# Turning the first stacks by halves of the heads in a fused convolution-attention kernel

### What is the reference?

```python
q = _hyperbolic_linear(h_ball, q_w).reshape(B, T, H, hd).transpose(0, 2, 1, 3)
k = _hyperbolic_linear(h_ball, k_w).reshape(B, T, H, hd).transpose(0, 2, 1, 3)
q2 = jnp.sum(q * q, axis=-1)
k2 = jnp.sum(k * k, axis=-1)
qk = jnp.einsum('bhqd,bhkd->bhqk', q, k)
attn = -(q2[..., :, None] + k2[..., None, :] - 2.0 * qk) / math.sqrt(hd)
attn = jnp.where(causal, attn, -jnp.inf)
attn = jax.nn.softmax(attn, axis=-1)
```

### What was edited?

The eight turns of pairs 0 and 1 in the first item become sixteen, each with four heads (128x512). The halves with heads 0 to 3 of both pairs come first and count on a new semaphore `turned_first`; those with heads 4 to 7 follow and count on `turned0` and `turned1`. In the first item the scores of round 0 wait for `turned_first` alone, and those of round 1 for `turned0` and `turned1`. The stacks of pairs 2 and 3 wait for both. Items 1 to 3 are as before.

```diff
-                for pr in range(PAIRS):
+                def first_turns():
+                    for hg in range(2):
+                        heads = slice(4 * hg, 4 * hg + 4)
+                        for pr in range(2):
+                            if hg == 0:
+                                sp.wait_ge(S["stack_x"], pr + 1)
+                                sp.wait_ge(S["stack_dup"], pr + 1)
+                            for t in (2 * pr, 2 * pr + 1):
+                                for side in range(2):
+                                    sp.dma_start_transpose(qkT[:, side, heads, t * P:(t + 1) * P],
+                                                           stack[:, pr, side, t % 2, heads, :, :].rearrange("p h g d -> p (h g d)")).then_inc(
+                                                               S[("turned_first", f"turned{pr}")[hg]], 16)
+
+                first_turns()
+                for pr in range(2, PAIRS):
                     turn(0, pr)
...
                 def attention(b, nb):
-                    for slot in range(2):
-                        pe.wait_ge(S[f"turned{slot}"], b * 128 + 64)
+                    if isinstance(b, int) and b == 0:
+                        pe.wait_ge(S["turned_first"], 128)
+                    else:
+                        for slot in range(2):
+                            pe.wait_ge(S[f"turned{slot}"], b * 128 + 64)
...
+                        if (r, kb) == (1, 0) and isinstance(b, int) and b == 0:
+                            for slot in range(2):
+                                pe.wait_ge(S[f"turned{slot}"], 64)
...
                     if pr >= 2 or not isinstance(b, int) or b > 0:
                         act.wait_ge(S[f"turned{pr % 2}"], b * 128 + pr // 2 * 64)
+                    if pr >= 2 and isinstance(b, int) and b == 0:
+                        act.wait_ge(S["turned_first"], 128)
```

More of the change, by code:

```diff
@@ L744, in token_block @@
                  "hsq_done", "h_full", "hT_hi", "hT_lo", "qkv_full", "qk_copied", "v_copied", "gsq_done", "fac_done",
-                 "scaled", "squared", "summed", "stack_hi", "stack_dup", "stack_lo", "stack_x", "turned0", "turned1",
+                 "scaled", "squared", "summed", "stack_hi", "stack_dup", "stack_lo", "stack_x", "turned_first", "turned0", "turned1",
                  "score_full", "exp_done", "av_step", "inv_done", "attn_done", "aT_hi", "aT_lo",
```

### What does the profiler show before the change?

The page is one execution under the profiler, slowest core; times in us unless marked ns, Lnnn a source line. Parts: engine busy times, 40 slices in busy tenths (PEclk is TensorE's granted clock), DMA queues, the critical chain, the costliest instruction groups (busy, mean ns, idle before and its releaser), DMA issues. The chain is left out here.

```text
span 1515.0 us, 27634 instructions
## 1 busy us (share of the span) xinstructions
PE 1203.6 (79%) x9325; PEld 814.1 (54%) x9326; DVE 772.1 (51%) x1458; ACT 691.1 (46%) x1318; POOL 491.2 (32%) x411
## 2 busy tenths in 40 slices
PE   3979987834898699779887985440999999999992
PEld 2546655622334434433443343440788888888882
DVE  4856765534555756565656354651354444444541
ACT  3565443425668557756675642230323323233221
POOL 3889997010600240040000000575123223232231
PEclk9999999967899999999999997555999999999996
DMA  5757899832800540081006005999334343343426
GB/s 167 179 128 194 208 210 220 163 97 42 181 1 1 113 138 1 1 150 47 1 7 132 1 8 146 248 254 230 68 54 52 46 55 47 50 56 42 55 35 228
DMA packets 330995, 153.67 MB, mean 101 GB/s; under 512 B 282144, under 2 KB 318240, under 8 KB 330784
## 3 DMA queue, kind: packets, MB, share of 16 engines
q1 hardware_dynamic: 297376, 94.84, 30.9%
q0 software_dynamic: 25184, 56.64, 16.2%
q10 hardware_dynamic: 8352, 1.08, 0.5%
HBM read 38.66 MB, written 50.67 MB: 59 GB/s over the span
## 5 line engine op out<-in xcount | busy, mean ns | idle before, releaser
L2097 ACT ACTIVATE moe_hid<-moe_hbank,moe_b1T 128x256 f32<-128x256 f32 x312 | 130.3, 471 | 265.5 <-PE moe_hbank L2054 265.5
L2054 PE MATMUL moe_hbank<-moe_xT,l_w1T 128*128 128x256 f16 x1872 | 212.2, 274 | 42.4 <-DMA moe_xT<-rows_scratch 41.0
L2033 POOL DMA_INDIRECT acc_scratch<-moe_y,moe_meta x78 | 121.9, 1563 | 312.0 <-DVE moe_y L2124 289.4
L2054 PEld LDWEIGHTS moe_hbank<-moe_xT,l_w1T 128*128 x1872 | 183.7, 98 | 64.7 <-issue 42.8
L2069 PE MATMUL moe_ybank<-l_w2T,moe_hid_hi 128*128 x1248 | 206.4, 273 | 0.3 <-DVE moe_hid_lo L2111 0.3
L1136 ACT ACTIVATE block_probs<-block_bank 128x1024 f32<-128x1024 f32 (+1 forms) x192 | 144.5, 808 | 74.3 <-PE block_bank L898 61.5
L2069 PE MATMUL moe_ybank<-l_w2T,moe_hid_lo 128*128 x624 | 170.1, 273 | 0.0
L2109 DVE TENSOR_SCALAR moe_hid_hi<-moe_hid 128x2048 f16<-128x2048 f32 x39 | 47.8, 1226 | 215.0 <-ACT moe_hid L2097 215.0
L792 POOL COPY block_stack<-block_stack 128x512 f16<-128x512 f16 x16 | 10.6, 661 | 412.2 <-ACT block_stack L1120 412.2
L895 PE MATMUL block_bank<-block_qkT 128*128 128x512 f16 (+3 forms) x384 | 95.4, 336 | 47.1 <-issue 24.3
L2069 PEld LDWEIGHTS moe_ybank<-l_w2T,moe_hid_hi 128*128 128x128 f16 x1248 | 122.1, 98 | 14.8 <-issue 0.6
(11 more groups left out here) (339 smaller groups left out, 2504.6 us busy)
## 6 DMA issues: line engine op xcount, KB each, us to landing
front_raw<-in_L_ffn_w POOLq DMA_DIRECT2D x32, 512.0 KB, 4.9
w_parts<-front_raw_hi POOLq DMA_DIRECT2D x32, 256.0 KB, 5.0
w_parts<-front_raw_lo POOLq DMA_DIRECT2D x32, 256.0 KB, 5.7
front_shared<-in_x SPq DMA_DIRECT2D x8, 512.0 KB, 7.2
x_scratch<-conv_mixed SPq DMA_DIRECT2D x8, 512.0 KB, 3.7
front_shared<-x_scratch SPq DMA_DIRECT2D x16, 256.0 KB, 5.1
acc_scratch<-block_res SPq DMA_DIRECT2D x16, 256.0 KB, 2.3
route_tok<-acc_scratch SPq DMA_DIRECT2D x4, 1024.0 KB, 8.8
```

Source lines behind the costliest of these rows:

```text
L2033: pool.indirect_dma_start(acc, bass.IndirectOffsetOnAxis(ap=meta[r][:, t, 0:1].bitcast(U32), axis=0), y[r % 2][:, t, :], None, compute_op= ...
L2054: last = pe.matmul(hbank[:, c, :], w1T[:, e, wp, k, c * P:(c + 1) * P], xT[q][:, xp * CC + k, :], start=n == 0, stop=n == 5)
L2097: act.activation(hid[q][:, c, :], hbank[:, c, :], ACT.Gelu, bias=b1T[:, e, c:c + 1], scale=1.0 / (GAIN * GAIN)).then_inc(S["gelu_done"], 1)
```

### What were the times without the change?

| | |
|---|---|
| time, median of 3 (lowest to highest) | 1518.49 us (1515.06 to 1520.73) |
| the profiled execution: time, span | 1516.8 us, 1515.0 us |
| mean granted TensorE clock | 0.911 |
| busy: TensorE matmul / VectorE / ScalarE / GpSimd | 1203.6 / 772.1 / 691.1 / 491.2 us |
| token block, first item: first turn issued, first score matmul, first exp | 369.2, 382.0, 384.5 us |

### What did the forecast say?

The path setting the end was taken to run through the complete turns of pairs 0 and 1, stack 3, then exp. 9.1 us later turns plus 0.5 us clock restart: 1518.5 + 9.6 = 1528 us, 8 in 10 between 1521 and 1532.

### Did it help?

New time over old: 1.0056, so slower.

The kernel became slower: 1525.93 us (median of 30 runs) against 1516.33 us of the kernel before (median of 30 runs). The ratio is 1.0056, with a 95% interval of 1.0041 to 1.0072, which is 8.5 us, between 6 and 11. The two medians lie 9.6 us apart, inside the same interval.

A forecast was written before the change was run, and what follows sets the result against it.

The forecast's parts named there:

- A narrower turn hardly saves queue time: Turns of pairs 0 and 1, first item: a 128x512 turn takes 1.30 us with gap, against 1.48 for 128x1024.
- The exp stands behind the stack of pair 3, which waits for all of pair 1: First item's attention: first exp follows ScalarE's stack 3, which reuses slot 1 after pair 1's turns; both move 9.1 us.
- An earlier first matmul is worth nothing: First scores, first item: halves land about 1 us before 382, unused, as the exp still waits behind stack 3.
- 9.1 us from seven starts at 1.48 to fifteen at 1.30: Pair 1's last turn: from eighth, starting at 379.6, to sixteenth, at 388.7; stack 3 and first exp move 9.1 us.
- 0.5 us for a second restart at the low clock: TensorE after its first scores: idles again some 10 us and restarts at the low clock level, adding 0.5 us.
- Nothing behind absorbs the delay: After the first exp: attention, feed-forward and experts follow one another, so the whole delay reaches the end.
- The strongest way to the other side: Turn queue: time follows bytes, sixteen halves take eight whole turns' 12 us, kernel stays at 1518; within 0.5% chance 0.27.

### Why was the prediction right?

The main cause: a transposing DMA (a turn) cost SyncE's queue about 1.3 us with its gap, at each of the three widths tried, and the first exp of the attention stood behind a ScalarE step that waited for the last of the turns. Halving the turns doubled their number to sixteen, so that the last came later, and the first exp moved from 15.33 to 24.87 us after the first turn. That is 9.54 us, while the whole kernel lost 8.5 us (ratio 1.0056, 1.0041 to 1.0072). The forecast was 1528 us, 9.6 us above the 1518.5 us then known from three runs; measured were 1525.93 us, 9.6 us above the median of thirty. The mechanism was right. That the size fits to a tenth of a microsecond is in part luck, as three terms were off and cancelled, as told below.

**A narrower turn hardly saves queue time: right.** The forecast took 1.30 us a turn from DMAs of another stage with 256 or 512 columns. Measured, gap included, were 21.06 / 16 = 1.32 us. With turns of a quarter of the width a single one still took 1247 ns, 128x512 took 1264 and 128x1024 took 1330; the 32 of them took 41.35 us, and the kernel lost 2.07%. The Trainium skill, DMA: Bandwidth & Descriptors, in its rules for kernel authors, advises coalescing many small transfers and says that under 64 KB one pays mostly overhead. The trace agrees with the advice and shows the price earlier, at 128 KB for half a turn: half the bytes saved 5% of the time on the queue.

**The exp stands behind the stack of pair 3, which waits for all of pair 1: right.** The sixteenth turn started 19.8 us after the first, ScalarE began that stack at 22.35 us, and the exp followed 2.52 us behind its start, as it had before. With the same sixteen halves, but buffers of their own for the stacks of pairs 2 and 3, the first exp came at 12.97 us and not at 24.87. The time stayed at +0.56% all the same, because GpSimd then began its weight traffic earlier and the turns of pairs 2 and 3 ran into it: 19.17 us for eight of them. With that traffic held until those turns had landed they took 11.83 us, and the kernel was level with the one before (1.0008, 0.9985 to 1.0031). So the step was right, but the buffer is only half of a cure. Nor do halves become free by it: with whole turns, the same buffers and the same hold, the later scores (round 2) came at 31.35 us, with halves at 34.98.

**An earlier first matmul is worth nothing: right.** The first scores came 1.2 us earlier after the change (11.62 against 12.83 us), and TensorE then waited 12.00 us for the exp. With the first round made to wait for all sixteen halves the first score came at 22.5 us, the exp still at 24.87 us, and the kernel took 1.0072 times the time before (1.0044 to 1.010).

**9.1 us from seven starts at 1.48 to fifteen at 1.30: close, by two misses that cancel.** The exp moved by 9.54 us; the last turn started 19.8 us after the first, and the forecast had 19.5. But the 1.48 us was an average over sixteen turns, the later eight of which were slower and stood behind a gap. The eighth turn of the kernel before had started at 378.7 us and not at 379.6:

```profile
L825 SPq DMA_TRANSPOSE block_qkT<-block_stack x8: 1248/1328/1339, 369.2 to 378.7; - x8
```

That is 9.5 us behind the first, 1.36 a turn, so the start of the last turn moved by 10.3 us. The forecast left out that a half lands sooner: from issue to landing it took 3.3 us (median of these eight) for a whole turn and 2.5 us for a half. 10.3 less 0.8 is the 9.5 us measured.

**0.5 us for a second restart at the low clock: mis-sized.** The granted clock was at 0.50 in both kernels until after the exps had begun. From the first exp to the first score of round 1 it took 9.34 us before and 9.42 us after: the term is 0.1 us. The first scores before had been at the low clock as well, so the second idle time took nothing that the first had not already taken. The forecast was 0.4 us too low for the shift and 0.4 us too high here, and these two nearly cancel as well.

**Nothing behind absorbs the delay: right in this item.** Round 1 and round 2 came 9.62 and 9.63 us later, counted from the first turn. The first stores of the token block, at 506.73 and 519.52 us, show 12.79 us, of which 3.24 had been there before the first turn. Later the two executions close to 9.65 us (at the start of the routing, 928.73 and 938.38 us), which leaves 6.4 us behind the first turn. Nothing shows that the change gave the rest back. The two executions differ by 3.65 us in the one stretch from the first stores to the next load of tokens, where the mean granted clock was 0.92 before and 0.96 after, and two other kernels delayed in the same way keep all of their delay. With the first round held until all sixteen halves had landed, it was 9.55 us at the first stores and 9.77 us at the start of the routing; with 32 turns of a quarter of the width it was 29.70 and 29.68 us. All are counted from the first turn, against the kernel before.

**The strongest way to the other side**, that the queue's time follows the bytes so that nothing changes, did not happen: while the turns ran, the DMA share fell from 0.98 to 0.44 and the rate from 181 to 90 GB/s.

### What carries over to other kernels?

Before a DMA is split so that its consumer can start early, look at how the queue's time depends on its size: if it doesn't, each half costs as much as the whole and all that waits for the last piece comes later. Then ask who waits for the last piece. Here it was not the consumer for which the split was made, but the reuse of the source buffer, on the engine that the consumer waited for next. When such a wait is taken away, see which transfers of another engine start earlier for it, and what they collide with.

### What did the runs show of the hardware?

- The queue's time for a transposing DMA from SBUF to SBUF was 1330, 1264 and 1247 ns (medians) for 1024, 512 and 256 columns of 128 partitions. At 1024 columns the DMA engines were nearly full too (0.98), so these figures say nothing of wider turns. From issue to landing it took 3.4, 2.5 and 2.4 us (medians).
- Beside plain DMAs from GpSimd's queue (512 KB loads, 256 KB stores) a transposing DMA on SyncE's queue took much longer to issue: eight in 19.17 us instead of 11.4 to 11.8, and sixteen in 29.11 us instead of 22.22 with that traffic held.
- TensorE's low clock (granted clock 0.50, 1.2 GHz) did not fall further in 12 us more of idling, and the work that followed took the same time (9.42 us against 9.34). Where the clock had already risen to 1.00 an idle time did cost: with halved turns and buffers of their own for the stacks of pairs 2 and 3, 9.78 us of it ended at 0.50, and the next four score matmuls of 128x512 took 1.86 us instead of 1.04.
